# The transfers that place the queries' low parts, issued by GpSimd instead of the sync engine

**Profiler page.** The page is one execution under the profiler, slowest core; times in us unless marked ns, Lnnn a source line. Parts: engine busy times, 40 slices in busy tenths (PEclk is TensorE's granted clock), DMA queues, the critical chain, the costliest instruction groups (busy, mean ns, idle before and its releaser), DMA issues.

```text
span 423.3 us, 7406 instructions; the slowest of 8 cores (414.8 to 423.3 us)
## 1 busy us (share of the span) xinstructions
PE 385.1 (91%) x2796; PEld 331.7 (78%) x2796; DVE 275.7 (65%) x526; ACT 226.3 (53%) x413; POOL 113.6 (27%) x142
## 2 busy tenths in 40 slices
PE   0867989896899999977999999999999999999995
PEld 0656878784586777756899898998998989989894
DVE  6628556557758687367756767568666686676734
ACT  3414444664244454552783855937659377394750
POOL 7624131307203000000034061160520614306430
PEclk9988989999889999996899999999999999999999
DMA  7950214113101010021313211223032230320001
GB/s 188 205 110 22 55 35 141 38 27 114 42 2 39 16 26 2 2 99 49 114 51 111 101 46 67 101 102 110 2 111 101 99 105 9 113 100 2 1 2 39
DMA packets 17415, 28.56 MB, mean 67 GB/s; under 512 B 10860, under 2 KB 13596, under 8 KB 15204
## 3 DMA queue, kind: packets, MB, share of 16 engines
q1 hardware_dynamic: 17380, 28.09, 22.2%
HBM read 24.40 MB, written 0.41 MB: 59 GB/s over the span
## 4 chain that ended last, share of the span: by engine, by line
PE 52%; DVE 1%; issue 0%
PE ex_p_e L1549 21%; PE ex_p_h L1534 21%; PE ex_p_c L1565 3%; PE ex_p_l L1497 2%; PE ex_p_x L1515 2%; PE ex_p_l L1515 2%; PE ex_p_l L1505 1%; PE ex_p_c L1485 0%; DVE ex_y L1660 0%; PE ex_p_c L1559 0%; DVE x_all L1667 0%; DVE ex_eo L1656 0%; DVE ex_inv L1665 0%
## 5 line engine op out<-in xcount | busy, mean ns | idle before, releaser
L1549 PE MATMUL ex_p_e<-ex_w_hi,ex_h_hi 128*128 128x256 f32 x256 | 72.5, 283 | 0.0
L1549 PE MATMUL ex_p_e<-ex_w_hi,ex_h_lo 128*128 128x256 f32 x256 | 71.9, 281 | 0.0
L1549 PE MATMUL ex_p_e<-ex_w_lo,ex_h_hi 128*128 128x256 f32 x256 | 71.8, 281 | 0.0
L1632 DVE TENSOR_TENSOR ex_h_lo<-ex_h,ex_h_hi 128x512 fp32r<-128x512 f32 x64 | 43.4, 698 | 22.9 <-ACT ex_h_hi L1741 22.8
L1740 ACT ACTIVATE ex_h<-ex_p_h,b 128x512 f32<-128x512 f32 x64 | 44.2, 691 | 21.5 <-PE ex_p_h L1534 15.2
L1534 PE MATMUL ex_p_h<-ex_slots_hi,w_hi 128*128 128x512 f32 x128 | 50.8, 397 | 0.0
L1534 PE MATMUL ex_p_h<-ex_slots_hi,w_lo 128*128 128x512 f32 x128 | 50.6, 396 | 0.0
L1534 PE MATMUL ex_p_h<-ex_slots_lo,w_hi 128*128 128x512 f32 x128 | 50.5, 395 | 0.0
L1549 PEld LDWEIGHTS ex_p_e<-ex_w_hi,ex_h_lo 128*128 128x128 f32 x256 | 48.3, 189 | 0.4
L1549 PEld LDWEIGHTS ex_p_e<-ex_w_hi,ex_h_hi 128*128 128x128 f32 x256 | 48.2, 188 | 0.3
L1549 PEld LDWEIGHTS ex_p_e<-ex_w_lo,ex_h_hi 128*128 128x128 f32 x256 | 48.2, 188 | 0.0
(11 more groups left out here) (274 smaller groups left out, 884.8 us busy)
## 6 DMA issues: line engine op xcount, KB each, us to landing
w_raw<-in_ffn_w_dram SPq DMA_DIRECT2D x16, 1024.0 KB, 5.0
shared<-in_ctx_t_dram SPq DMA_DIRECT2D x4, 362.0 KB, 3.6
b<-in_ffn_b_dram SPq DMA_DIRECT2D x8, 128.0 KB, 2.9
w_raw<-in_ffn_slots_dram SPq DMA_DIRECT2D x1, 1024.0 KB, 5.8
qm_hi<-s_q_hi SPq DMA_DIRECT2D x16, 50.0 KB, 2.0
qm_lo<-s_q_lo SPq DMA_DIRECT2D x16, 50.0 KB, 2.0
qm_hi<-c_q_hi SPq DMA_DIRECT2D x16, 50.0 KB, 2.0
qm_lo<-c_q_lo SPq DMA_DIRECT2D x16, 50.0 KB, 2.0
```

The costliest lines, as they stand in the source:

```text
L1549: mm = pe.matmul(p_e[b % 2][:, 0:D], a[:, m, rows], w[:, m, :], start=m == 0 and n == 0, stop=m == HC - 1 and n == 2)
L1632: dve.tensor_tensor(h_lo[:, m, :], h[:, (HC * e + m) % 3, :], h_hi[:, m, :].bitcast(F32), ALU.subtract).then_inc(h_split, 1)
```

**Old kernel.**

| | before |
|---|---|
| median of 3 runs | 426.01 us |
| profiled execution, its time | 425.13 us |
| profiled execution, its span | 423.3 us (core 1, the slowest; others 414.8 to 420.3) |
| TensorE busy | 385.1 us (91%) |
| VectorE busy | 275.7 us (65%) |
| ScalarE busy | 226.3 us (53%) |
| GpSimd busy | 113.6 us (27%), 142 instructions |
| DMA queue q1, hardware_dynamic | 17380 packets, 28.09 MB, 22.2% of 16 engines |

**Task.**

```python
x = x + attn(layernorm(x), Wq, Wk, Wv, Wo)            # q, k rotated; causal; softmax(q k^T / 4) v
x = x + xattn(layernorm(x), ctx, Wq, bq, Wk, bk, ...)  # softmax(q k^T / 4) v over 361 rows
x = x + ffn(rmsnorm(x), slots, w1, b1, w2, b2)         # softmax routing to 8 experts x 128 slots
# in both attentions, for each sequence b:
q = split_heads(...)         # (16 heads, 100, 16)
score = einsum('bqd,bkd->bqk', q, k)
```

**Change tried.** The four transfers of the low part leave the sync engine's program and are put into GpSimd's, in the self-attention right behind `sum_k` in its list (place `qk`), in the cross-attention at place `qT`. The transfers, their waits and their semaphores are the same. What stays on the sync engine are the four transfers of the high part.

```diff
+        def place_rows(engine, q, qm, slot, placed):
+            for a in range(HP):
+                rows = slice(V2 * a, V2 * a + V2)
+                engine.dma_start(qm[rows, slot, :, a, :].bitcast(F32), q[rows].bitcast(F32)).then_inc(placed, 16)
...
             def s_place_q(b):
-                place(s_q_rounded, s_q_left, s_q_hi, s_q_lo, s_q_hi_placed, s_q_lo_placed, b, b,
-                      (s_sT_made, NT * (b - 2)) if b >= 3 else None, (s_sT_made, NT * (b - 1)) if b >= 2 else None)
+                if b >= 3:
+                    sp.wait_ge(s_sT_made, NT * (b - 2))
+                sp.wait_ge(s_q_rounded, b + 1)
+                place_rows(sp, s_q_hi, qm_hi, b % 3, s_q_hi_placed[b % 2])
...
+            def s_place_lo(b):
+                if b >= 2:
+                    pool.wait_ge(s_sT_made, NT * (b - 1))
+                pool.wait_ge(filled, Q_FILLED)
+                pool.wait_ge(s_q_left, b + 1)
+                place_rows(pool, s_q_lo, qm_lo, b % 2, s_q_lo_placed[b % 2])
+
+            def c_place_lo(b):
+                if b + 2 < B:
+                    pool.wait_ge(s_sT_made, NT * (b + 3))
+                else:
+                    pool.wait_ge(c_sT_made, UNITS * (b + 3 - B))
+                pool.wait_ge(c_q_left, b + 1)
+                place_rows(pool, c_q_lo, qm_lo, (B + b) % 2, c_q_lo_placed[b % 2])
...
-            stages([(0, [(sum_k, -1, sa["qk"]), (after_first(lambda b: s_normalise(pool, b)), -2, sa["mx2"]), (only(0, leave_context, 0), -1, sa["xn"]), (only(0, clear_c_v), -1, sa["mx3"])]),
+            stages([(0, [(sum_k, -1, sa["qk"]), (after_first(lambda b: s_normalise(pool, b)), -2, sa["mx2"]), (only(0, leave_context, 0), -1, sa["xn"]), (only(0, clear_c_v), -1, sa["mx3"]), (s_place_lo, 0, sa["qk"] + 0.001)]),
                     (CONTEXT, [(after_first(leave_context), -1, cx["v2"])]),
-                    (CROSS, [(c_normalise, -2, xa["mx15"]), (add_bias_to_x, 0, xa["max"]), (only(0, scale_slots), 0, xa["mx6"]),
+                    (CROSS, [(c_place_lo, -1, xa["qT"] + 0.001), (c_normalise, -2, xa["mx15"]), (add_bias_to_x, 0, xa["max"]), (only(0, scale_slots), 0, xa["mx6"]),
                              ])], *STEPS)
```

More of the change, by code:

```diff
@@ L466, in c_place_q @@
             def c_place_q(b):
-                place(c_q_rounded, c_q_left, c_q_hi, c_q_lo, c_q_hi_placed, c_q_lo_placed, b, B + b,
-                      (s_sT_made, NT * (b + 2)) if b + 1 < B else (c_sT_made, UNITS * (b + 2 - B)),
-                      (s_sT_made, NT * (b + 3)) if b + 2 < B else (c_sT_made, UNITS * (b + 3 - B)))
+                if b + 1 < B:
+                    sp.wait_ge(s_sT_made, NT * (b + 2))
+                else:
+                    sp.wait_ge(c_sT_made, UNITS * (b + 2 - B))
+                sp.wait_ge(c_q_rounded, b + 1)
+                place_rows(sp, c_q_hi, qm_hi, (B + b) % 3, c_q_hi_placed[b % 2])
             def load_slots(b):
```

**Outcome.** Run time went up by 1.4%.

The changed kernel takes 431.19 us, the median of 4 runs (429.8 to 433.48), against 426.09 us before (4 runs, 424.69 to 427.1). The ratio is 1.0137, with a 95% interval of 1.0085 to 1.019: slower by 1.4%, 5 to 6 us.

The account below looks back on a forecast made before the run. The prediction took TensorE's in-order, almost always busy program to set the end. Three self-attention delays, (3.7 - 0.6) + (3.7 - 1.3) + (3.7 - 3.5) = 5.7 us, some 4.5 kept, gave 430.5 us, between 426.5 and 435.5.

Parts of the forecast that it names:

- TensorE waits for GpSimd's half of the context's low part, in two steps and hardly in the third: Self-attention: issues delay the context's low part before TensorE's key projections; 3.7 us each, less 0.6, 1.3 and 3.5 us slack.
- the third delay: Third self-attention step: GpSimd's 3.54 us of idle time hides nearly all of the issues; term 3.7 - 3.5 us.
- The cross-attention costs nothing: Cross-attention: no cost expected, since the normalised rows are ready some microseconds ahead of their reader.
- The price of the issues: Four issues on GpSimd: estimated at 3.7 us, between the sync engine's 2.48 us and twice that.
- upper bound of 9.3 us: Sum of the three self-attention delays at the issues' highest price: 9.3 us; at the lowest price 3.1 us.
- the three terms: Delays in the first three self-attention steps, issue price less slack: (3.7 - 0.6) + (3.7 - 1.3) + (3.7 - 3.5) us.
- How much of it is kept: Of 5.7 us of delays, some 4.5 us reach the end, as VectorE and ScalarE catch up while TensorE stands.
- The other side: GpSimd's issues take far less than 2.48 us, slack covers them, time stays at 426.0 us; within 0.5%: chance 0.2.

**Why the prediction was right in its direction and time, and wrong in two sizes.**

**The main cause.** In the self-attention GpSimd works through its list in order: the sum of the rotated keys, now the four transfers, a layernorm, and then one half of the context's low part, which TensorE's next key projection waits for. The four issues occupy GpSimd for 2.2 to 2.4 us. In two of the steps there was less idle time than that to take them up, so TensorE's waits ahead of two key projections grew from 1.51 and 1.14 us to 4.02 and 2.44 us, and the kernel from 426.09 to 431.19 us (ratio 1.0137, 1.0085 to 1.019). It is the place in the list and GpSimd's time there, not the queue: with all transfers still on GpSimd but ahead of the sum of the keys, where GpSimd is idle, the ratio was 1.0034 (1.0005 to 1.0063); with no transfer on GpSimd but a spare tile cleared for 2.2 us at the same place, TensorE waited the same 4.0 and 2.5 us, the two steps of the pipeline in which it waits (each from the sum of one sequence's keys to the next) took 20.8 and 20.9 us, as in the changed kernel (20.8 and 21.1; before 18.3 and 19.0), and the ratio was 1.0113 (1.0022 to 1.0203).

**TensorE waits for GpSimd's half of the context's low part, in two steps and hardly in the third: right.** The forecast named the waits and the order, and said that 3.5 us of idle time on GpSimd would hide nearly all of the third delay. The third projection idled 0.76 us before the change (core 2) and 0.75 after, since GpSimd had 3.54 us to spare there.

**The cross-attention costs nothing: not contradicted, to within 0.7%.** With GpSimd issuing only the cross-attention's low parts the ratio was 1.003 (0.9991 to 1.007); with only the self-attention's, 1.0136 (1.0082 to 1.0191), all of the loss.

**The price of the issues: too high.** The prediction took four issues by GpSimd at 3.7 us, midway between the sync engine's 2.48 us and twice that. They took 2.42, 2.23 and 2.25 us, slightly less than the sync engine's. In its place the first step goes like this: 2.4 us of issues, less 0.6 us of idle time, and 0.7 us that was not foreseen, because three of GpSimd's small operations now ran beside subtractions of VectorE's and took 0.27, 0.60 and 0.51 us instead of 0.19 each. This gives the 2.5 us that TensorE's first wait grew by. In the second step it is 2.2 us less 1.3 us of slack, and 0.3 us because the last operation of the layernorm and the low part took 1.44 and 1.08 us instead of 1.22 and 0.95; TensorE's second wait grew by 1.3 us. The sum of the waits grew by 3.8 us; the forecast had 5.7. (Its upper bound of 9.3 us is a slip: twice 2.48 us for each of the three terms gives 9.5.)

**How much of it is kept: too low.** The prediction held that about 80% of the longer waits would reach the end, 4.5 us. In fact 3.8 us of waits became 5.1 to 5.8 us of time (the interval of the ratio allows 3.6 to 8.1), and 4.6 us in the two steps alone; 0.8 of 3.8 would have been 3.0 us. The forecast was half right in that other waits get shorter: on core 2 three of them, 0.77, 0.23 and 0.67 us before, come to a total of 0.34. Left out was TensorE's clock. These are the windows on core 2 from 30 to 70 us, before and after; the columns are length, busy time of TensorE's matmuls and weight loads, of VectorE, ScalarE and GpSimd with the instruction counts, then the granted clock:

```profile
30.00:70.00 40.00, 35.68 (x284) 30.53 (x283) 25.59 (x55) 19.03 (x43) 9.92 (x15) 0.96 0.24 67
```

```profile
30.00:70.00 40.00, 33.21 (x245) 28.53 (x243) 23.63 (x49) 17.90 (x41) 13.80 (x23) 0.91 0.25 66
```

On this core the granted clock falls from 0.96 to 0.91 of full speed (2.4 GHz; the other level is 1.2 GHz). Over the two steps and in the mean of the eight cores, TensorE's time outside its matmuls grew from 4.9 to 7.6 us, 2.7 us: the 3.8 us of longer waits less 1.1 us that shorter ones gave back. Its busy time for the same matmuls grew from 32.4 to 34.3 us, 1.9 us, and together that is the 4.6 us by which the two steps grew. Before the change three of the eight cores had the full clock through the first step and seven through the second; after it none had in either. The lower clock was thus not new, but came to every core and to both steps. With the spare tile cleared for 1.4 us the busy time was 33.8 us, for 2.2 us 34.1, and with the transfers ahead of the sum 32.7. That the longer waits brought the clock down is argued from this order and not shown by itself; no run held the clock fixed. Two errors of opposite sign, 1.9 us too much waiting and a kept share of 0.8 where it was about 1.4, made the forecast of 430.5 us come out 0.7 us from the measured median. That closeness is luck.

The Trainium skill, page "TensorE: Matmul & The Clock Gate", Part 1, says that a monitor halves TensorE's clock according to how busy the array has recently been; the rows here agree, with a granted clock under full speed in both steps on all eight cores behind the longer waits, where it was so on five and on one of them before.

**The other side: not what happened.** The prediction's strongest way to an unchanged time was that GpSimd hands its transfers off at once, in far less than 2.48 us. Each issue by GpSimd is a busy 0.55 us of its own, in order with its arithmetic.

**Open.** With the transfers ahead of the sum 0.34% remains, and with the cross-attention's alone 0.3% that zero cannot be told from. In the first case the two steps of the self-attention hold 0.35 of 1.4 us, in the second none.

**What to carry to other kernels.**

An engine with 27% busy time is not free at every place in its list: read what stands behind the spot where work is inserted, who waits for that, and how much idle time lies in between. Here the same four transfers cost 1.4% behind the sum of the keys and 0.3% ahead of it, one place away. When TensorE's waits grow, count its matmuls as well, over whole steps and on all cores: here they took 1.9 us more, and what other waits gave back was 1.1 us. One group of matmuls on one core would have misled, as most of what it lost the next one gained.

**What the runs showed of the hardware that was not expected.**

- Four issues by GpSimd took 2.23 to 2.44 us (548 ns median for one), the sync engine's four 2.48 us (587 ns median); from issue to landing both took 2.0 us in the median. The Trainium skill, page "DMA: Bandwidth & Descriptors", Specifications, puts the first-byte latency of GpSimd's path at about 1 us and of the sync engine's at 0.6; no such difference shows in the landing times of this case.
- The same 32 transfers, 1.64 MB, were 4608 packets on the sync engine's queue (its count fell from 17380 to 12772) and 1024 packets on GpSimd's. The landing times did not differ by it.
- GpSimd's operations on 100 x 1 elements, 0.19 us where VectorE was idle, took 0.60 and 0.51 us where VectorE subtracted two tiles in SBUF at the same time. VectorE's timeline of the changed kernel, core 1:

```profile
33.17 0.69 DVE L839 TENSOR_TENSOR w_o_lo<-w_raw,w_o_hi 128x512 fp32r<-128x512 f32 x1
33.78 0.68 DVE L839 TENSOR_TENSOR xw_q_lo<-w_raw,xw_q_hi 128x512 fp32r<-128x512 f32 x1
```

  They overlap the two slow operations, which GpSimd began at 33.31 and 34.00 us. The same slowing came with clears instead of transfers ahead (0.59 and 0.51 us), so the transfers are not its cause. The Trainium skill, page "SBUF — State Buffer", section "Who interferes with whom", says that a VectorE instruction with two SBUF inputs contends with a GpSimd instruction that reads SBUF; the trace agrees with it.
